# Sampling weights in a PSUM bank, and a nearest-code stage that squares 512 tokens at once

### What does this kernel compute?

```python
# layer 0: deformable convolution, cut to its core
x_proj = inputs @ w_in + b_in
x1 = gelu(layernorm(depthwise_conv3x3(inputs)))
offset = x1 @ w_off + b_off                      # 8 groups x 9 points x (x, y) a token
mask = softmax(x1 @ w_mask + b_mask)             # 8 groups x 9 points
# each point: 4 corners of x_proj (32 channels of its group), weighted by the bilinear
# weights, by the validity of the corner and by the mask, summed over corners and points
out = jnp.sum(samp * maskg[..., None], axis=4)
x = x + out @ w_out + b_out

# layer 1: nearest code of 1024
dis = sum(xf * xf) + sum(e * e) - 2 * xf @ e
x = x + embeddings.T[argmin(dis)]

# layer 2: linear attention; layer 3: attention with a scalar gate per token
```

### What does the change do?

The 288 weights of a tile are copied by ScalarE from `win` (SBUF) to a PSUM bank, and the products read them there. The bank is taken from `psO`, which shrinks from two banks to one. Its users move: the offset projection writes to `psF` (or `psP` for the first image), and the nearest-code stage, which held squares and index rows of two quarters in `psO`, keeps one. That stage now normalises a chunk of 512 tokens in two instructions, squares it in one, and computes the four columns of squared sums before the first scores, in place of two normalisations, one square and one column for each quarter of 128 tokens.

```diff
-        wts = win[:, :, GK:NW].rearrange("p s (k a) -> p s k a", a=4)
-        gts, sqs = ([R3[:, o + k * (2 * C + P):o + k * (2 * C + P) + C].rearrange("p (h n) -> p h n", h=CH) for k in range(2)]
-                    for o in (0, C))
-        x2c, idf = sb("x2c", [P, 2]), sb("idf", [P, 1])
+        x2c, idf = sb("x2c", [P, QT]), sb("idf", [P, 1])
-        dg = R3[:, 2 * C:2 * C + P]
+        dg = R3[:, 4 * C:4 * C + P]
+        sq = big[:, 6144:7168].rearrange("p (h n) -> p h n", h=CH)
-        psO = pb("psO", [P, 2, 512])
+        psO = pb("psO", [P, 512])
+        psW = pb("psW", [P, 512])
+        wps = psW[:, 0:4 * GK]
 # order of the work, after the last part of a tile
                             else:
                                 do("tail", n, b, first + s)
+                                if not (final and par and image_end and last):
+                                    do("weights_up", n + 1, 1 - par, half + par)
 # ScalarE
             def vq_a(pi, s, q, par, i):
-                m0 = (pi * CHUNKS + s) * QT
-
-                def normed(q):
-                    m = m0 + q
-                    act.wait_ge(S["vq_mm"], m + 1)
-                    affine(lambda h: gts[q % 2][:, h, :], lambda h: xp[:, par, h, q * P:(q + 1) * P], "P")\
-                        .then_inc(S["vq_gt"], 1)
-                    act.wait_ge(S["vq_gt"], m + 1)
-                    act.activation(sqs[q % 2], gts[q % 2], ACT.Square).then_inc(S["vq_sq"], 1)
-
-                def scored(q):
-                    m = m0 + q
-                    act.wait_ge(S["vq_mm"], m + 3)
-                    act.wait_ge(S["vq_diag"], m + 1)
-                    act.activation(x2c[:, q % 2:q % 2 + 1], psO[:, q % 2, 0:1], ACT.Copy).then_inc(S["vq_x2"], 1)
-
+                c = pi * CHUNKS + s
                 if q == 0:
                     act.wait_ge(S["nP_done"], pi * 3 + 1)
                     act.wait_ge(S[f"xp{par}"], (pi * 24 + i + 1) * 16)
-                    normed(0)
-                    normed(1)
-                    scored(0)
-                if q + 2 < QT:
-                    normed(q + 2)
-                if q + 1 < QT:
-                    scored(q + 1)
+                    act.wait_ge(S["vq_mm"], c * QT + 2)
+                    affine(lambda h: gn[:, h, :], lambda h: xp[:, par, h, :], "P").then_inc(S["vq_gt"], 1)
+                    act.wait_ge(S["vq_gt"], c + 1)
+                    act.wait_ge(S["vq_q"], c * QT + 1)
+                    hold(act)
+                    act.activation(sq, gn, ACT.Square).then_inc(S["vq_sq"], 1)
+                    act.wait_ge(S["vq_xx"], c + 1)
+                    act.activation(x2c[:, :], psO[:, 0:QT], ACT.Copy).then_inc(S["vq_x2"], 1)
+            def weights_up(n, slot, half):
+                act.wait_ge(S[f"of{slot}"], (half + 1) * 16)
+                act.wait_ge(S["c_own"], n * 2 + 4)
+                hold(act)
+                act.activation(wps, win[:, slot, GK:NW], ACT.Copy).then_inc(S["w_ps"], 1)
 # TensorE
+            def squares(pi, s):
+                pe.wait_ge(S["vq_sq"], pi * CHUNKS + s + 1)
+                for q in range(QT):
+                    ins = over_h(psO[:, q:q + 1], lambda h: sq[:, h, q * P:(q + 1) * P], lambda h: const("mhalf"))
+                ins.then_inc(S["vq_xx"], 1)
             def scores(pi, s, q):
                 m = (pi * CHUNKS + s) * QT + q
-                pe.wait_ge(S["vq_sq"], m + 1)
                 pe.wait_ge(S["vq_sc"], m + 1)
-                over_h(psO[:, q % 2, 0:1], lambda h: sqs[q % 2][:, h, :], lambda h: const("mhalf"))
                 for nh in range(2):
                     k = slice(nh * 512, nh * 512 + 512)
-                    ins = over_h(scores_of(q)[:, k], lambda h: gts[q % 2][:, h, :], lambda h: emb[:, h, k])
+                    ins = over_h(scores_of(q)[:, k], lambda h: gn[:, h, q * P:(q + 1) * P], lambda h: emb[:, h, k])
                 ins.then_inc(S["vq_mm"], 1)
 # in vq_a of TensorE, ahead of the first scores of a chunk
+                    squares(pi, s)
 # in ln_d of TensorE
-                    ins = over_h(psO[:, q // 2, o:o + NPROJ], lambda h: ge[:, h, q * P:(q + 1) * P],
+                    ins = over_h((psP if first else psF)[:, q // 2, o:o + NPROJ], lambda h: ge[:, h, q * P:(q + 1) * P],
 # VectorE, nearest
-                dve.wait_ge(S["vq_x2"], m + 1)
-                dve.scalar_tensor_tensor(sc[:, q % 2, :], scores_of(q), x2c[:, q % 2:q % 2 + 1], e2, ALU.add, ALU.add)\
+                dve.wait_ge(S["vq_x2"], pi * CHUNKS + s + 1)
+                dve.wait_ge(S["vq_mm"], m + 3)
+                hold(dve)
+                dve.scalar_tensor_tensor(sc[:, q % 2, :], scores_of(q), x2c[:, q:q + 1], e2, ALU.add, ALU.add)\
                     .then_inc(S["vq_sc"], 1)
 # VectorE, products and sum_a
                 dve.tensor_tensor(quads, quads,
-                                  wts[:, slot, k, :].rearrange("p k a -> p (k a)").unsqueeze(2)
+                                  wps[:, 4 * j * HK:4 * (j + 1) * HK].unsqueeze(2)
                                   .broadcast_to([P, HK * 4, GC]), ALU.mult).then_inc(S["c_own"], 1)
             def sum_a(n, slot, half, part, turn):
-                dve.wait_ge(S[f"of{slot}"], (half + 1) * 16)
+                dve.wait_ge(S["w_ps"], n + 1)
                 dve.wait_ge(S[f"gath{part}{slot}"], (turn + 1) * (GK * 16))
                 products(n, slot, 0)
```

More of the change, by code:

```diff
@@ L252, in build @@
             "scalar": {"f_applied": 1, "q_ev": 1, "q_T": 1, "l_ev": 1},
-            "tensor": {"proj": 1, "tab_mm": 3, "vq_mm": 2, "km_mm": 1, "q_mm": 1, "q_ctx": 1, "l_mm": 1},
+            "tensor": {"proj": 1, "tab_mm": 3, "vq_mm": 2, "vq_q": 1, "km_mm": 1, "q_mm": 1, "q_ctx": 1, "l_mm": 1},
         }
@@ L256, in build @@
             f_loadA f_loadB f_stat f_applied conv_own cvT ln_own ln_var ln_root ln_scale ln_done lnT gelu proj
-            w_y w_done offst off_stored staged tab_mm tab_evac tab0 tab1 tab_free
+            w_y w_done w_ps offst off_stored staged tab_mm tab_evac tab0 tab1 tab_free
             of0 of1 lm mexp w_own gath00 gath01 gath10 gath11 c_own samp_ready sampT sT_ready so
@@ L260, in build @@
             emb_ld big_free xp0 xp1 xp_rel xst st_done
-            vq_gt vq_sq vq_mm vq_x2 vq_sc vq_own vq_diag vq_bc vq_hot vq_q vq_upd
+            vq_gt vq_sq vq_xx vq_mm vq_x2 vq_sc vq_own vq_diag vq_bc vq_hot vq_q vq_upd
             km_gn km_mm km_red km_own km_row km_rowc
@@ L456, in first_front @@
                 pieces = [("ln_" + k, 0, 0, True) for k in "abcde"]
-                pieces += [("offsets_in", n, n, 0) for n in range(2)]
+                pieces += [("offsets_in", n, n, 0) for n in range(2)] + [("weights_up", 0, 0, 0)]
                 pieces += [()] * (len(pieces) % 2)
@@ L772, in qkv_c @@
                 hold(act)
-                act.activation(qT[:, :, at(s * CHUNK + q * P)], psO[:, 0, 0:C].rearrange("p (h n) -> p h n", h=CH),
+                act.activation(qT[:, :, at(s * CHUNK + q * P)], psO[:, 0:C].rearrange("p (h n) -> p h n", h=CH),
                                ACT.Copy).then_inc(S["q_T"], 1)
@@ L866, in _ @@
                                first_apply=first_apply,
-                               table_a=table_a, ln_b=ln_b, ln_c=ln_c, ln_d=ln_d, ln_e=ln_e,
+                               table_a=table_a, ln_b=ln_b, ln_c=ln_c, ln_d=ln_d, ln_e=ln_e, weights_up=weights_up,
                                sum_c=sum_c))
@@ L909, in spread @@
                 pe.wait_ge(S["vq_diag"], m + 3)
-                mm(psO[:, q % 2, P:2 * P], ones_m, dg).then_inc(S["vq_bc"], 1)
+                mm(psO[:, P:2 * P], ones_m, dg).then_inc(S["vq_bc"], 1)
             def vq_a(pi, s, q, par, i):
@@ L976, in qkv_c @@
                 for h in range(CH):
-                    ins = pe.transpose(psO[:, 0, h * P:(h + 1) * P], qn[:, h * P:(h + 1) * P], ident)
+                    ins = pe.transpose(psO[:, h * P:(h + 1) * P], qn[:, h * P:(h + 1) * P], ident)
                 ins.then_inc(S["q_tr"], 1)
@@ L1145, in vq_a @@
                 dve.wait_ge(S["vq_bc"], m + 1)
-                dve.tensor_tensor(hot, psO[:, q % 2, P:2 * P].unsqueeze(1).broadcast_to([P, CB, P]),
+                dve.tensor_tensor(hot, psO[:, P:2 * P].unsqueeze(1).broadcast_to([P, CB, P]),
                                   code.unsqueeze(2).broadcast_to([P, CB, P]), ALU.is_equal)\
@@ L1153, in vq_b @@
                     nearest(pi, s, q + 1)
-                dve.wait_ge(S["vq_q"], m + 1)
+                dve.wait_ge(S["vq_q"], m + 2)
                 xq = xp[:, par, :, q * P:(q + 1) * P]
@@ L1359, in ln_e @@
                 w, own = Steps(c, W_STEPS), S["w_own"]
-                proj = psO[:, :, 0:2 * NPROJ].rearrange("p a (b n) -> p a b n", b=2)
+                proj = (psP if first else psF)[:, :, 0:2 * NPROJ].rearrange("p a (b n) -> p a b n", b=2)
                 def every(x):
```

### Where does the old version spend its time?

The page is one execution under the profiler, slowest core; times in us unless marked ns, Lnnn a source line. Parts: engine busy times, 40 slices in busy tenths (PEclk is TensorE's granted clock), DMA queues, the critical chain, the costliest instruction groups (busy, mean ns, idle before and its releaser), DMA issues.

```text
span 26729.5 us, 136638 instructions
## 1 busy us (share of the span) xinstructions
PE 8251.8 (31%) x30664; PEld 5800.4 (22%) x30664; DVE 13116.9 (49%) x14606; ACT 3739.6 (14%) x7541; POOL 19744.2 (74%) x18436
## 2 busy tenths in 40 slices
PE   2001132431424223341333314243142422323055
PEld 2001121321313112221222212132131311211033
DVE  4323553357534664346643475345753466433454
ACT  1000000113000220003100130011300022000214
POOL 5777777777777777777777777777777777777720
PEclk6555566665656556665666656666565655655576
DMA  2222222222222222222222222222222222222211
GB/s 78 60 67 75 58 73 72 74 88 72 69 74 80 79 75 72 73 85 71 76 73 71 87 69 74 72 75 87 72 69 74 80 79 72 65 60 73 61 43 36
DMA packets 1064967, 1912.49 MB, mean 72 GB/s; under 512 B 328689, under 2 KB 567537, under 8 KB 1064562
## 3 DMA queue, kind: packets, MB, share of 16 engines
q0 software_dynamic: 589824, 1209.14, 16.3%
q1 hardware_dynamic: 474738, 699.17, 7.8%
HBM read 1582.98 MB, written 324.01 MB: 71 GB/s over the span
## 4 chain that ended last, share of the span: by engine, by line
POOL 73%; issue 22%; PE 2%; DVE 1%; ACT 0%; DMA 0%; POOLq 0%; SPq 0%; ACTq 0%; DVEq 0%
POOL gath L652 73%; PE psP L874 1%; PE psF L874 1%; PE psM L874 0%; ACT wx L800 0%; DVE i L1134 0%; DVE big L1127 0%; DVE m L1131 0%; ACT R L695 0%; PE psO L874 0%; DVE wx L1254 0%; DVE samp L1456 0%; POOLq L649 0%; ACT R L762 0%; PE psO L977 0%
## 5 line engine op out<-in xcount | busy, mean ns | idle before, releaser
L652 POOL DMA_INDIRECT gath<-table,win x18432 | 19744.0, 1071 | 5833.5 <-issue 5833.5
L1449 DVE TENSOR_TENSOR gath<-gath,win 128x4608 f32<-128x4608 f32 x512 | 2536.7, 4954 | 8840.0 <-DMA gath<-table,win 8840.0
L1456 DVE TENSOR_REDUCE samp<-gath 128x128 f32<-128x4608 f32 x512 | 4064.6, 7939 | 3.2
L800 ACT ACTIVATE wx<-big,nb,x1c 128x1024 f32<-128x1024 f32 x1024 | 1259.6, 1231 | 2499.4 <-DVE dn L1254 2474.4
L1254 DVE CUSTOM_DVE_ANT_0 wx<-wx,big 128x1024 f32<-128x1024 f32 x1024 | 1244.8, 1224 | 428.6 <-ACT wx L800 380.2
L874 PE MATMUL psF<-w_in,stg 128*128 128x256 f32 x4352 | 1253.9, 455 | 264.3 <-ACT stg L832 243.1
L1060 PE MATMUL psS<-cst,samp 128*128 128x128 f32 x512 | 144.6, 376 | 3675.0 <-DVE samp L1456 3674.6
L874 PE MATMUL psP<-wx,R 128*128 128x256 f32 x3072 | 1172.0, 538 | 154.3 <-ACT R L695 138.9
L874 PE MATMUL psM<-big 128*128 128x128 f32 x8192 | 1161.5, 310 | 168.6 <-DVE big L1146 168.6
L874 PEld LDWEIGHTS psM<-big 128*128 128x128 f32 x8192 | 1136.6, 224 | 257.3 <-DVE big L1146 195.8
L874 PEld LDWEIGHTS psF<-w_in,stg 128*128 128x128 f32 x4352 | 997.6, 234 | 510.3 <-issue 293.1
(11 more groups left out here) (172 smaller groups left out, 14092.6 us busy)
## 6 DMA issues: line engine op xcount, KB each, us to landing
gath<-table,win POOLq DMA_INDIRECT x18432
xp<-x SPq DMA_DIRECT2D x384, 512.0 KB, 4.2
table<-R SPq DMA_DIRECT2D x238, 512.0 KB, 2.9
x<-xp SPq DMA_DIRECT2D x128, 512.0 KB, 2.9
R<-in_xT SPq DMA_DIRECT2D x112, 512.0 KB, 5.3
sampling<-wout SPq DMA_DIRECT2D x64, 720.0 KB, 3.6
win<-sampling SPq DMA_DIRECT2D x256, 180.0 KB, 2.4
xr<-in_xT SPq DMA_DIRECT2D x256, 128.0 KB
```

Of the source, the lines that this page charges most:

```text
L652: pool.indirect_dma_start(gath[:, slot, k, :], None, table[:, :], bass.IndirectOffsetOnAxis(ap=win[:, slot, k:k + 1].bitcast(U32), axis=0))\
L800: act.activation(ex[:, j % 2, :], x02[:, 0, j * 1024:(j + 1) * 1024], ACT.Exp, bias=nb[:, 2, at(s * QT + q, 1)], scale=x1c[:, at(s * QT + ...
L1449: dve.tensor_tensor(quads, quads, wts[:, slot, k, :].rearrange("p k a -> p (k a)").unsqueeze(2) .broadcast_to([P, HK * 4, GC]), ALU.mult). ...
L1456: return dve.tensor_reduce(samp[:, j * P:(j + 1) * P].rearrange("p (g c) -> p g c", g=G // 2), gath[:, slot, j * HK:(j + 1) * HK, :].rearr ...
```

### What were the times without the change?

| | before |
|---|---|
| median of 3 executions | 26714.42 us (26697.99 to 26716.61) |
| profiled execution, time / span | 26731.34 / 26729.5 us |
| granted TensorE clock, mean | 0.616 of full speed |
| GpSimd (gathers), busy | 19744.2 us, 74% of the span |
| VectorE, busy | 13116.9 us, 49% |
| TensorE matmul / weight load, busy | 8251.8 / 5800.4 us |
| ScalarE, busy | 3739.6 us, 14% |
| chain that ended last | GpSimd 73%, issue 22%, TensorE 2%, VectorE 1% |
| first and last gather start | 217.1 and 25577.0 us |

### Faster or slower?

The edit saved 7.5% of the run time.

| | before | after |
|---|---|---|
| median | 26715.51 us (4 executions) | 24706.1 us (4 executions, 24692.97 to 24729.3) |
| ratio, with its 95% interval | | 0.925 [0.9234, 0.9266] |
| span of the profiled execution | 26729.5 us | 24691.2 us |
| first to last start of a gather | 217.1 to 25577.0 us | 219.7 to 23555.5 us |
| from the last start to the end | 1152.5 us | 1135.7 us |

By the medians the kernel became 2009 us faster. In the profiled executions, whose spans differ by 2038 us, the stretch in which gathers run (from the first to the last start) shortened by 25359.9 - 23335.8 = 2024 us, and the stretch behind the last gather by 17 us.

A forecast was written before the change was run, and what follows sets the result against it. The prediction took the queue of gathers on GpSimd to bound the kernel while images are sampled. Its terms: 26714 - 2050 (gathers no longer stretched) + 25 (longer nearest-code chain), about 24690 us, range 24500 to 24930.

The forecast's parts named there:

- the term behind the last gather: Nearest-code stage: three more squares and sums before the first scores cost 3 us a chunk, 8 chunks, 25 us in all.
- a period of 1.25 us: GpSimd while images are sampled: a free gather takes 0.94 us with 0.30 us issue before each.
- The main cause: VectorE's 4.96 us weighting product, both inputs in SBUF, stretches the gather issued during it to 4.56 us; PSUM weights avoid this.
- 4.0 us a product: Nearest-code stretch: 552 gathers lie 61 us over 0.944 us each for 15 products; for 512 products 2050 us.
- 36 us in an attention stretch of 740 us: Attention stretch: 519 gathers lie 92 us over, 14 products explain 56 us; the rest, from other VectorE work, stays.
- The way to the other side: Weighting products: they block gathers whatever their inputs' memory if they write SBUF; only the longer chain remains, about 26740 us.

### Why was the prediction right, but for the term behind the last gather?

**What bounds the kernel.** The prediction took the gathers on GpSimd for the path, with a period of 1.25 us and no wait for a buffer. That held before and after: their idle time was 5833.5 and 5836.0 us, of which 217 and 220 us lie ahead of the first gather and the rest, 0.30 us each time, between one gather and the next, while VectorE's wait for gathers fell from 8840.0 to 6651.7 us. Shorter gathers could be cashed in full because VectorE had that slack in nearly every tile.

**The main cause.** A gather issued during a weighting product with both inputs in SBUF ended only after the product; with the weights in PSUM it does not. The mean gather went from 1071 to 961 ns, 2024 us in 18432 gathers, which covers the whole change of 2009 us in the medians. In the trace of the kernel before, 510 of the 512 products hold up one gather each, to 0.81 to 0.83 us behind their end (the other two start behind the last gather); in the kernel after, none does. With the copy made all the same, but into SBUF, the kernel took 26707.23 us and gathers were at 1070 ns again, so neither the shared tile of indices and weights nor the order of the work is the cause. With one product of two reading PSUM it took 25758.58 us, about half of the gain. The Trainium skill, "SBUF — State Buffer", section "Who interferes with whom", says that a VectorE instruction with two SBUF inputs contends with a GpSimd instruction that reads SBUF, because its second input comes through the read interface that the two share. The traces agree in what they can show: 4.56 to 5.49 us beside a product of two SBUF inputs, 0.94 us beside one with an input in PSUM, of the same length and writing the same SBUF tile. That it is the gather's read of its indices that is held up was not tried.

**The size of the gain.** Predicted were 4.0 us a product, from the excess of gathers in one stage, and 2050 us in all; measured were 2024 us, 3.95 us a product. It is less than the product's 4.95 us because a gather that is under way when the product starts runs on to its end, and only the next one waits: in the kernel before, the gather started 0.03 us ahead of a product (which began at 6841.73 us) took 0.94 us, and the next one 4.56.

```profile
6841.70 0.94 POOL L652 DMA_INDIRECT gath<-table,win  x1 [0.30 <-issue]
```

The two products of a tile differ, 3.80 us for the first and 4.11 us for the second, by the times of the kernels in which both, one and none of the two read PSUM. The trace of the kernel before shows why: the gather that is held up starts on average 1.14 us into a first product and 0.61 us into a second, so that it has less of the first to wait for.

**What stays.** The prediction left 36 us in an attention stretch of 740 us to other VectorE work. After the change 37 us are left there in 650 us, and none in the nearest-code stage. Put down to the instruction that each gather overlaps most, some 35 of the 37 us stand beside instructions with two SBUF inputs, 23 of them beside the one in this timeline of the kernel after:

```profile
8402.25 1.21 DVE L1255 CUSTOM_DVE_ANT_0 wx<-wx,big 128x1024 f32<-128x1024 f32 x1
8402.80 1.49 POOL L654 DMA_INDIRECT gath<-table,win  x1 [0.30 <-issue]
```

**The step that failed.** The prediction added 25 us for the nearest-code stage behind the last gather, 3 us for each of 8 chunks, because normalising and squaring 512 tokens stands ahead of the first scores. Nearly the 3 us are there: the first score addition of a chunk waits some 5.0 in place of 2.2 us. What was left out is that the third and fourth quarters no longer wait for a column of squares of their own, and win back 0.6 us each (2.33 in place of 2.94 us). So the term was mis-sized: at one and the same TensorE clock it is an estimated 1.5 us a chunk, 12 us in place of 25.

The measured stretch behind the last gather even became shorter, 1135.7 against 1152.5 us, and that goes with the clock: the chunks of this stage ran at a granted 1.00 in the kernel after and at 0.88 to 0.96 in the kernel before. The same new stage at 0.82 to 0.96, in the kernel with the new stage alone, made that stretch 1179.1 us. This kernel took 26724.9 us beside 26724.2, ratio 1.0 [0.9991, 1.001], an interval of some 27 us either way, which can tell neither 12 nor 25 us from nothing. That the forecast of 24690 us came within 16 us of the 24706.1 measured is luck in part: in the profiled executions the gathers gave 26 us less than forecast, and the stretch behind them lay 42 us below its term.

**The way to the other side** was that a product that writes SBUF blocks gathers whatever it reads. It writes the same SBUF tile as before, and gathers beside it take 0.94 us.

### What carries over to other kernels?

When a queue of gathers on GpSimd is the path, look for single gathers far above the median (here 4.56 against 0.94 us) and see which VectorE instruction runs at that moment; the excess over the median of the gathers beside that instruction, summed, is what moving one of its inputs to PSUM can give, if VectorE has slack. A small operand that is broadcast over a large one is the cheap one to move: here a copy of 409 ns a tile bought 7.9 us. A term for a stage that is made serial is a sum of what its start loses and what its later parts no longer wait for, and both have to be counted, at the same granted clock.

### What did the runs show of the hardware that was not expected?

The cost of an overlap does not simply follow the time that VectorE spends on instructions with two SBUF inputs. Beside a row of short instructions with two SBUF inputs (the depthwise convolution, 0.67 us apart) the gathers of the kernel after ran on at 1.02 us each, only 0.08 us more than alone:

```profile
8382.48 6.71 DVE L1325 SCALAR_TENSOR_TENSOR R<-pad,dwk,R 128x512 f32<-128x512 f32 x10
8383.68 1.02 POOL L654 DMA_INDIRECT gath<-table,win  x1 [0.30 <-issue]
8385.01 1.02 POOL L654 DMA_INDIRECT gath<-table,win  x1 [0.30 <-issue]
8386.33 1.02 POOL L654 DMA_INDIRECT gath<-table,win  x1 [0.30 <-issue]
```

Of a 4.95 us product a gather pays some 4 us; of this convolution of ten instructions and 6.71 us the six gathers beside it pay some 0.5 us together. Over the whole kernel after, 684 us of such convolution instructions cost the gathers some 64 us (an estimate: each gather's excess over 0.944 us, put down to the instruction that it overlaps most), where 2537 us of products had cost 2024 us before.

It is no rule that short instructions let a gather through. In the kernel before, beside a row of 16 of the same kind, one gather took 8.97 us and ended 0.81 us behind the row, as behind a single long product:

```profile
19003.62 10.69 DVE L1324 SCALAR_TENSOR_TENSOR R<-pad,dwk,R 128x512 f32<-128x512 f32 x16
19004.36 1.48 POOL L652 DMA_INDIRECT gath<-table,win  x1 [0.30 <-issue]
19006.15 8.97 POOL L652 DMA_INDIRECT gath<-table,win  x1 [0.30 <-issue]
```

That happened to two of the 18432 gathers before and to none after, where the longest took 1.99 us. Why a gather mostly gets its turn between the short ones was not tested; they are another operation on other tiles, so that it is their length that counts is not shown.
